# A transformer layer on eight cores: the projections are fed into the attention loop, and a pair of heads runs in the row halves of the tensor engine

## The chip, the cores and the metric

The kernel runs on the 8 cores of one Trainium2 chip. Each core has five engines: TensorE (PE, matrix products; its weight loads are listed as PEld), VectorE (DVE), ScalarE (ACT), GpSimd (POOL) and SyncE (SP, which issues DMAs). The metric is the time of the slowest core, in microseconds. Every core does the same amount of work: one batch item belongs to two cores, and each of them makes the output of one half of its 4096 tokens.

## The reference, cut to what matters

One layer: attention with a layer norm ahead of it and one behind, then a feed-forward network with routed and shared experts, iterated twice, again between two layer norms. The change concerns the attention and all that prepares it.

```python
x = x + _layernorm(attn(_layernorm(x)))          # x: 4 x 4096 x 1024
x = x + _layernorm(ffn(_layernorm(x)))

def attn(x, qkv_w, qkv_b, proj_w, proj_b):       # 16 heads of 64
    qkv = einsum('bsd,ed->bse', x, qkv_w) + qkv_b
    q, k, v = heads of qkv
    attn = softmax(einsum('bhqe,bhke->bhqk', q, k) / 8)
    out = einsum('bhqk,bhke->bhqe', attn, v)
    return einsum('bsd,ed->bse', out, proj_w) + proj_b
```

So a core needs the keys and values of all 4096 tokens of its batch item and the queries of its own 2048.

## The kernel before

The program is a row of blocks, with a barrier of all engines between two of them. In a block every engine has its own written-out list of instructions, and semaphores tie them together; nothing reorders them.

**First block** (`pre_*`). Tokens come in 8 chunks of 512, four tiles of 128 each. `stats` on DVE makes the mean and variance of a tile, `rstd` on ACT the root, `norm` on ACT the normalised tile in bf16 (`xn`), PE turns it by eight transposes, DVE copies it to `XnT` (`evac_tok`). The 24 tiles of the weights are turned the same way into `wT`. Then PE makes products in units of eight matmuls with 128 contracted rows and 512 columns, into banks 0 to 3 in turn: per chunk 8 units of keys, 8 of queries in the first four chunks, 8 of values. DVE takes out keys and values, ACT queries and the squares from which `sel_sum` makes the sums of squares per head, which go into a bound on the scores (row `C8`). Keys, queries and values are stored to DRAM (`s_kt`, `s_qt`, `s_v`).

**Second block** (`att_*`). One head at a time: `load_head` brings keys, queries and values of a head back. `scores(n)` makes three products (keys of a tile of 128 as weights with 64 rows and one more for the bound, 512 queries as moving columns) into three banks, ACT takes the exponential of the 1536 columns in one instruction (L755) into one of four buffers `Ab`, and `values(n)` makes three products of the values (128 rows, 64 columns and one of ones for the sum) with it, into banks 6 and 7. 2048 such units are 683 groups. When a block of 1024 queries is done, DVE copies the accumulators (L777), the sums go through DRAM to be spread (L615 to L619), and DVE scales (L783). Meanwhile POOL loads and scales the weights of the later blocks, behind waits. At the end PE turns the 8 tiles of the projection's weights and ACT copies them.

**Behind it** come a block with the output projection and the second norm (`head_*`, its first product is L836) and the feed-forward network (L1001 and on). The change doesn't touch either.

## Time and profile before

| | us |
|---|---|
| three timed runs | 2426.47, 2497.51, 2650.64 (median 2497.51) |
| profiled execution, its own time | 2418.26 |
| its span, slowest of 8 cores | 2416.7 (others from 2400.3) |
| PE busy | 2120.6 (88%) |
| ACT busy | 1637.3 (68%) |
| DVE busy | 1017.7 (42%) |
| POOL busy | 277.1 (11%) |
| mean granted TensorE clock, by core | 0.954 to 0.958 of 2.4 GHz |

Busy shares are means over stages with different limits. PE's busy time takes in the tail of each product, in which the next one already runs. The rows below are of the slowest core, core 0.

### The profile page before, as it was taken

Reading aid. Unit: us, or ns where it says so; the run is one execution under the profiler, and the core shown is the slowest. Engines: PE = TensorE matmul, PEld = TensorE weight load, DVE = VectorE, ACT = ScalarE, POOL = GpSimd, SP = SyncE. Lnnn points to the kernel's source line nnn. Section 1 sums busy time; section 2 is a strip of 40 time slices with the busy share of each in tenths; the row PEclk is TensorE's granted clock in tenths of the full one; section 3 lists DMA queues with packets and bytes.
Section 4 is the critical chain, followed back from the end, with each engine's and each line's share of the span. In section 5 each row is a group of like instructions: output and inputs, shape, how many; then the busy total and the mean of one; then the engine's idle time right before and its main releaser. Section 6 shows DMA issues by size and latency. Waiting matters only on the chain. (4 is left out here: it accounts for less than half of the span.)

```text
span 2416.7 us, 35587 instructions; the slowest of 8 cores (2400.3 to 2416.7 us)
## 1 busy us (share of the span) xinstructions
PE 2120.6 (88%) x11253; PEld 1053.9 (44%) x11344; DVE 1017.7 (42%) x1432; ACT 1637.3 (68%) x1832; POOL 277.1 (11%) x317
## 2 busy tenths in 40 slices
PE   4999996999999999999999865888979797989875
PEld 3444442444444444444444433463636363645533
DVE  6433652000001000001000566677595959596870
ACT  1344334999999999999999445656556556655542
POOL 1200000110011110000000230001121202021212
PEclk9999997999999999999999987989999999999988
DMA  8995754333332222222110471023545444363546
GB/s 183 136 161 100 131 73 101 72 75 84 84 78 62 62 62 45 49 45 45 32 32 10 138 244 58 18 80 111 170 140 166 140 131 160 113 200 105 184 157 209
DMA packets 192241, 256.42 MB, mean 106 GB/s; under 512 B 80112, under 2 KB 110832, under 8 KB 191040
## 3 DMA queue, kind: packets, MB, share of 16 engines
q1 hardware_dynamic: 143536, 216.67, 33.6%
q0 software_dynamic: 48528, 37.47, 9.7%
q8 instruction: 101, 1.65, 0.3%
q14 instruction: 76, 0.62, 0.1%
HBM read 228.18 MB, written 50.59 MB: 115 GB/s over the span
## 5 line engine op out<-in xcount | busy, mean ns | idle before, releaser
L755 ACT ACTIVATE Ab<-pf 128x1536 bf16<-128x1536 f32 (+1 forms) x683 | 922.8, 1525 | 21.2 <-PE pf L723 16.9
L706 PE MATMUL pf<-QTa,KTa 65*128 65x512 bf16 x2048 | 556.3, 380 | 29.7 <-DMA QTa<-C 17.6
L723 PE MATMUL pf<-Ab,Vb 128*65 128x512 bf16 x2048 | 554.6, 380 | 10.8 <-DVE Osb L777 10.8
L1257 ACT ACTIVATE T<-pf 128x512 f32<-128x512 f32 x480 | 261.5, 605 | 106.7 <-PE pf L1090 41.6
L723 PEld LDWEIGHTS pf<-Ab,Vb 128*65 128x65 bf16 x2048 | 226.1, 111 | 242.7 <-issue 23.8
L706 PEld LDWEIGHTS pf<-QTa,KTa 65*128 65x128 bf16 x2048 | 160.0, 96 | 336.4 <-issue 246.4
L777 DVE COPY Osb<-pf 65x1024 f32<-65x1024 f32 x32 | 39.1, 1221 | 601.3 <-PE pf L723 601.3
L1153 PE MATMUL pf<-ring,hrT 128*128 128x512 bf16 x510 | 137.8, 396 | 50.3 <-DMA ring<-s_fw 49.3
L394 PE MATMUL pf<-XnT,wT 128*128 128x512 bf16 x748 | 178.2, 382 | 3.3 <-DVE XnT L445 1.3
L1085 PE MATMUL pf<-CW,HL 128*128 128x512 bf16 x458 | 138.6, 412 | 19.5 <-ACT T L1257 17.5
L532 ACT ACTIVATE sqt<-Kst 128x512 bf16<-128x512 bf16 x64 | 40.3, 629 | 155.9 <-DVE Kst L470 144.3
L1090 PE MATMUL pf<-CW,HG 128*128 128x512 bf16 x466 | 134.6, 392 | 0.9
L1001 PE MATMUL pf<-intT,ring 128*128 128x256 bf16 x1024 | 116.2, 275 | 13.3 <-ACT intT L1227 8.4
L783 DVE TENSOR_TENSOR OT<-Osb,rb 64x1024 bf16<-64x1024 f32 x32 | 39.0, 1218 | 192.2 <-DMA rb<-s_rc 192.2
L397 PE MATMUL pf<-wT,XnT 128*128 128x512 bf16 x500 | 114.8, 379 | 1.7 <-DVE wT L445 1.3
L394 PEld LDWEIGHTS pf<-XnT,wT 128*128 128x128 bf16 x768 | 74.4, 98 | 87.8 <-issue 4.8
L1001 PEld LDWEIGHTS pf<-intT,ring 128*128 128x128 bf16 x1024 | 100.2, 99 | 27.6 <-issue 15.5
L1153 PEld LDWEIGHTS pf<-ring,hrT 128*128 128x128 bf16 x512 | 48.9, 99 | 121.6 <-issue 69.3
L1257 ACT ACT_TABLE_LOAD x64 | 82.1, 1283 | 14.9 <-PE pf L1082 14.0
L1597 POOL TENSOR_TENSOR FO<-FO,XB 128x1024 f32<-128x1024 f32 x16 | 70.7, 4420 | 154.1 <-ACT FO L1296 154.1
L1085 PEld LDWEIGHTS pf<-CW,HL 128*128 128x128 bf16 x480 | 48.5, 103 | 87.2 <-issue 42.8
L1210 ACT ACTIVATE hrT<-pf,fb_pp 128x256 bf16<-128x256 f32 x128 | 52.8, 471 | 48.3 <-PE pf L1001 48.2
(228 smaller groups left out, 2483.3 us busy)
## 6 DMA issues: line engine op xcount, KB each, us to landing
ring<-s_fw SPq DMA_DIRECT2D x384, 256.0 KB, 5.0
xt<-xb SPq DMA_DIRECT2D x32, 512.0 KB, 15.5
s_v<-Vst SPq DMA_DIRECT2D x8, 1040.0 KB, 15.7
Vb<-s_v SPq DMA_DIRECT2D x16, 520.0 KB, 7.6
s_kt<-Kst SPq DMA_DIRECT2D x8, 1024.0 KB, 9.4
KTa<-s_kt SPq DMA_DIRECT2D x16, 512.0 KB, 7.0
rb<-s_rc SPq DMA_DIRECT2D x32, 256.0 KB, 4.5
f2f<-fw SPq DMA_DIRECT2D x16, 512.0 KB, 6.6
```

The costliest lines, as they stand in the source:

```text
L394: mm = t.matmul(bank(u % 4), wTv[:, kc, e0:e0 + 128], XnTv[:, c & 1, kc, :], start=kc == 0, stop=kc == 7)
L397: mm = t.matmul(bank(u % 4), XnTv[:, c & 1, kc, (v // 2) * 128:(v // 2 + 1) * 128], wTv[:, kc, 2048 + (v % 2) * 512:2560 + (v % 2) * 512], ...
L706: mm = t.matmul(bank(u % 6), KTa[bi][0:65, kt * 128:(kt + 1) * 128], QTa[bi][0:65, q0:q0 + 512], start=True, stop=True)
L723: mm = t.matmul(bank(6 + hf)[0:65, :], Vbv[:, kt, :], Abuf[n % 4][:, u % 3 * 512:u % 3 * 512 + 512], start=kt == 0, stop=kt == 31)
L755: a.activation(out=Abuf[n % 4][:, 0:w], in_=bank(3 * (n % 2), 3)[:, 0:w], func=AF.Exp, scale=0.125) \
L1001: mm = t.matmul(ps, weights(kc), rhs[kc], start=kc == 0, stop=kc == last)
L1085: t.matmul(ps, HLv[it][:, c, tok], CWv[:, c, cols], start=c == 0, stop=False)
L1090: mm = t.matmul(ps, HGv[it][:, c, tok], CWv[:, c, cols], start=False, stop=c == 3)
L1153: mm = t.matmul(bank(4 + hf), hrTv[:, i, b * 128:(b + 1) * 128], ring[:, base + hf * 512:base + hf * 512 + 512], start=False, stop=i == 15)
L1210: a.activation(out=dst, in_=pf[0:parts, tile_at[n]:tile_at[n] + 256], func=AF.Gelu, bias=bias) \
L1257: a.activation(out=TS[slot][:, hf * 512:(hf + 1) * 512], in_=bank(n % 4), func=func) \
L1597: q.tensor_tensor(FO[B % 2], FO[B % 2], XB, ALU.add)
```

## The change

The two blocks become one. The first part of it still norms and turns all tokens, now into an `XnT` that holds all 4096 of them, but makes only the keys and queries of the first pair of heads and the values of the first two pairs. ACT, not DVE, copies the turned tiles out (`turned`), and `stats` runs a chunk ahead of the norms.

The attention goes pair by pair (`j`), 4 blocks of 512 queries, 32 tiles of 128 keys: 128 steps for a pair, 1024 in all. A step has two scores, one of each head, with the 64 rows of a head's keys in either row half of PE; one exponential over 1024 columns with a bias per partition (the bound, now one number for a pair and a query block, `nshift`); and four value products with 64 keys and 128 columns each (64 of values and 64 of ones), in two turns, between which the row halves change banks (`values_first`, `values_second`).

Into the steps of pair j the work for pair j + 1 is put: `units` lists it, and `spread` gives each unit of keys, queries or values two bundles of eight products with both halves (16 matmuls of 256 columns), at every second step. A unit uses banks 6 and 7 and begins when DVE has taken out the one before. Norm sums (`NK`, `NQ`) and weight tiles (`WK`, `WQ`, `WV`, in the last pair the projection's `P`) are units of one piece. Nothing of keys, queries and values goes through DRAM any more. The weights of the later blocks share their place with `XnT`, so POOL loads them when the last unit of the seventh pair is made.

```diff
-    def att_tensor(t):
-        def scores(n):
-            if n >= 2:
-                t.wait_ge(sem["a_exp"], n - 1)
-            for u in range(3 * n, min(3 * n + 3, NU)):
-                h, q0, kt = u // 128, (u // 64) % 2 * 1024 + u % 2 * 512, u // 2 % 32
-                bi, use = h & 1, h // 2 + 1
-                if u % 128 == 0:
-                    if h < 2:
-                        t.wait_ge(sem["v_kone"], h + 1)
-                    t.wait_ge(sem["d_K%d" % bi], 16 * use)
-                    t.wait_ge(sem["d_Q%d" % bi], 32 * use)
-                mm = t.matmul(bank(u % 6), KTa[bi][0:65, kt * 128:(kt + 1) * 128],
-                              QTa[bi][0:65, q0:q0 + 512], start=True, stop=True)
-            mm.then_inc(sem["t_qk"], 1)
...
-                mm = t.matmul(bank(6 + hf)[0:65, :], Vbv[:, kt, :], Abuf[n % 4][:, u % 3 * 512:u % 3 * 512 + 512],
-                              start=kt == 0, stop=kt == 31)
...
-    def att_scalar(a):
-        for n in range(NGR):
-            a.wait_ge(sem["t_qk"], n + 1)
-            if n >= 4:
-                a.wait_ge(sem["t_av"], n - 3)
-            w = 512 * min(3, NU - 3 * n)
-            a.activation(out=Abuf[n % 4][:, 0:w], in_=bank(3 * (n % 2), 3)[:, 0:w], func=AF.Exp, scale=0.125) \
-                .then_inc(sem["a_exp"], 1)
...
+    units, first_of, weight_order = [], [0], []
+
+    def queue_unit(kind, j, i):
+        if kind in ("WK", "WQ", "WV", "P"):
+            weight_order.append(len(units))
+        units.append((kind, j, i))
+
+    for c in range(8):
+        if c == 0:
+            queue_unit("WK", 0, 0)
+            queue_unit("WV", 0, 0)
+            queue_unit("WV", 1, 0)
+            queue_unit("WQ", 0, 0)
+        queue_unit("K", 0, c)
+        queue_unit("V", 0, 2 * c)
+        queue_unit("NK", 0, c)
+        if c < 4:
+            queue_unit("Q", 0, c)
+        queue_unit("V", 0, 2 * c + 1)
+        if c < 4:
+            queue_unit("NQ", 0, c)
+        first_of.append(len(units))
+    for j in range(7):
+        jv = j // 2 * 2 + 2
+        queue_unit("WK", j + 1, 0)
+        queue_unit("WQ", j + 1, 0)
+        for i in range(13):
+            if i < 12:
+                queue_unit("K" if i < 8 else "Q", j + 1, i % 8)
+            if i in (1, 2) and j % 2 == 0 and jv < 8:
+                queue_unit("WV", jv + i - 1, 0)
+            if 3 <= i < 11 and jv < 8:
+                queue_unit("V", jv, j % 2 * 8 + i - 3)
+            if i >= 1:
+                queue_unit("NK" if i <= 8 else "NQ", j + 1, (i - 1) % 8)
...
+    def spread(j):
+        at_step = 0
+        for n in range(first_of[8 + j], first_of[9 + j]):
+            for k in range(0, unit_pieces(n), 8):
+                fed[j, at_step] = (n, k, min(k + 8, unit_pieces(n)))
+                at_step += 2 if unit_pieces(n) > 1 else 1
+            if units[n][0] in ("NK", "NQ") and n + 1 < first_of[9 + j]:
...
+        def piece(n, k):
+            kind, j, i = units[n]
+            if k == 0 and n >= 1:
+                t.wait_ge(sem["v_e"], n)
...
+            elif kind in ("K", "Q"):
+                c0, kc = (0 if kind == "K" else 128), k % 8
+                if k == 8:
+                    t.wait_ge(sem["t_cr"], cross_no[n] + 1)
+                for r in range(2):
+                    s = (k // 8 + r) % 2
+                    mm = t.matmul((lo, hi)[s][:, 0:256], wkqv[64 * r:64 * r + 64, kc, c0:c0 + 128],
+                                  XnTv[64 * r:64 * r + 64, kc, i * 512 + s * 256:i * 512 + s * 256 + 256],
+                                  start=k == 0, stop=k == 15)
...
+        def scores(p):
+            j, qb, kt = p // 128, p // 32 % 4, p % 32
+            if p >= 2:
+                t.wait_ge(sem["a_exp"], p - 1)
+            if p % 128 == 0:
+                t.wait_ge(sem["v_e"], made(j))
+            for a in range(2):
+                mm = t.matmul(bank(2 * (p % 2) + a), Kp[j % 2][64 * a:64 * a + 64, kt * 128:(kt + 1) * 128],
+                              Qp[j % 2][64 * a:64 * a + 64, qb * 512:(qb + 1) * 512], start=True, stop=True)
+            mm.then_inc(sem["t_qk"], 1)
+
+        def values(p, turn):
+            j, kt = p // 128, p % 32
+            for r in range(2):
+                a = (p + turn + r) % 2
+                mm = t.matmul(bank(4 + a), Vpw[64 * r:64 * r + 64, j % 4, kt, 64 * a:64 * a + 128],
+                              Abuf[p % 4][64 * r:64 * r + 64, a * 512:(a + 1) * 512],
+                              start=kt == 0 and turn == 0, stop=kt == 31 and turn == 1)
+            return mm
+
+        def values_first(p):
+            t.wait_ge(sem["a_exp"], p + 1)
+            if p % 32 == 0 and p > 0:
+                t.wait_ge(sem["v_s"], p // 32)
+            values(p, 0).then_inc(sem["t_av1"], 1)
+
+        def values_second(p):
+            t.wait_ge(sem["t_av1"], p + 1)
+            values(p, 1).then_inc(sem["t_av"], 1)
+
...
+            t.wait_ge(sem["a_tr"], 4 * c + 4)
+            for i in range(4):
+                for n in quarter(c, i):
+                    for k in range(unit_pieces(n)):
+                        piece(n, k)
+                if c < 7:
+                    token_tile(4 * c + 4 + i)
+        t.wait_ge(sem["g_ones"], 4)
+        scores(0)
+        scores(1)
+        for p in range(NP):
+            if p % 32 != 0:
+                values_first(p)
+            if p + 2 < NP:
+                scores(p + 2)
+            if (p // 128, p % 128) in fed:
+                n, k0, k1 = fed[p // 128, p % 128]
+                for k in range(k0, k1):
+                    piece(n, k)
+            if p % 32 == 0:
+                values_first(p)
+            values_second(p)
...
+            norm(4 * c)
+            norm(4 * c + 1)
+            turned(4 * c)
+            norm(4 * c + 2)
+            turned(4 * c + 1)
+            norm(4 * c + 3)
+            turned(4 * c + 2)
+            if c < 7:
+                rstd(c + 1)
+            turned(4 * c + 3)
+        for p in range(NP):
+            if p % 128 == 0:
+                a.wait_ge(sem["g_ns"], p // 128 + 1)
+            a.wait_ge(sem["t_qk"], p + 1)
+            if p >= 4:
+                a.wait_ge(sem["t_av"], p - 3)
+            a.activation(out=Abuf[p % 4], in_=bank(2 * (p % 2), 2), func=AF.Exp, scale=0.125,
+                         bias=nshift[:, p // 32:p // 32 + 1]).then_inc(sem["a_exp"], 1)
...
+            elif kind in ("K", "Q"):
+                dst = (Kp if kind == "K" else Qp)[j % 2][:, i * 512:(i + 1) * 512]
+                bias = qkvb_pp[:, 8 + j:9 + j] if kind == "K" else qkvb_pp[:, j:j + 1]
+                v.tensor_scalar(dst.rearrange("p (b n) -> p b n", b=2), bank(6, 2).rearrange("p (b n) -> p b n", b=2)[:, :, 0:256], bias,
+                                None, ALU.add) \
+                    .then_inc(sem["v_e"], 1)
+                m = square_no[kind, j, i]
+                if m >= 2:
+                    v.wait_ge(sem["t_u"], square_sum[m - 2] + 1)
+                v.wait_ge(sem["v_e"], n + 1)
+                v.tensor_tensor(sqt[m % 2], dst, dst, ALU.mult).then_inc(sem["v_sq"], 1)
...
+        def lift(s):
+            v.wait_ge(sem["t_av"], 32 * (s + 1))
+            if s > 0:
+                v.wait_ge(sem["v_na"], 2 * s)
+            v.tensor_copy(Ssum, bank(4, 2)).then_inc(sem["v_s"], 1)
...
+        for p in range(NP):
+            if (p // 128, p % 128) in fed:
+                n, k0, k1 = fed[p // 128, p % 128]
+                if k1 == unit_pieces(n):
+                    unit(n)
+            if p >= 32 and p % 32 == 4:
+                invert(p // 32 - 1)
+            if p >= 32 and p % 32 == 13:
+                scale(p // 32 - 1)
+            if p >= 32 and p % 32 == 15:
+                place_out(p // 32 - 1)
+            if p % 32 == 31:
+                lift(p // 32)
+        invert(31)
+        scale(31)
+        place_out(31)
+        v.wait_ge(sem["a_sw"], 1)
+        v.tensor_scalar(swpp[:, 1:2], swpp[:, 0:1], -1.0, 1.0, ALU.mult, ALU.add)
 
```

PE's list in the attention, before: scores and values of one head in threes (names after the arrow: output, moving or stationary operands).

```order
265 L706 MATMUL pf<-QTa_99,KTa_97 128x512 x3
266 L723 MATMUL pf<-Ab_104,Vb_101 65x512 x3
267 L706 MATMUL pf<-QTa_99,KTa_97 128x512 x3
268 L723 MATMUL pf<-Ab_105,Vb_101 65x512 x3
269 L706 MATMUL pf<-QTa_99,KTa_97 128x512 x3
```

PE's list there now, in the first pair: `L538` are scores, `L546` values, `L503` a bundle for the next pair's keys.

```order
83 L538 MATMUL pf<-Qp_76,Kp_74 128x512 x2
84 L503 MATMUL pf<-XnT,wkq 128x256 x16
85 L546 MATMUL pf<-Ab_81,Vp 128x512 x2
86 L546 MATMUL pf<-Ab_82,Vp 128x512 x2
87 L538 MATMUL pf<-Qp_76,Kp_74 128x512 x2
88 L546 MATMUL pf<-Ab_82,Vp 128x512 x2
89 L546 MATMUL pf<-Ab_79,Vp 128x512 x2
90 L538 MATMUL pf<-Qp_76,Kp_74 128x512 x2
91 L503 MATMUL pf<-XnT,wkq 128x256 x16
```

Where three scores and three values stood in turn, a step has two scores and four values, and in every second one a bundle of 16 stands between the scores and the second values.

ACT's list at the end of a chunk of the first stage, before.

```order
29 L532 ACTIVATE sqt<-Kst 128x512 x5
30 L513 ACTIVATE rs<-mv,eps_pp 128x4
31 L515 ACTIVATE rs<-rs 128x4
32 L532 ACTIVATE sqt<-Kst 128x512 x2
33 L524 ACTIVATE xn<-xt,nm,rs 128x1024
```

And now.

```order
9 L600 ACTIVATE rs<-mv,eps_pp 128x4
10 L602 ACTIVATE rs<-rs 128x4
11 L617 ACTIVATE XnT<-pf 128x8x128
12 L611 ACTIVATE xn<-xt,nm,rs 128x1024 x2
13 L617 ACTIVATE XnT<-pf 128x8x128
```

The squares are gone from ACT, the copies of turned tiles are new, and the roots for the chunk after the next (rows 9 and 10) stand in front of the last copy of a chunk (row 11).

## Rows read from the trace of the kernel before

**Rows 1.** The page's first line

```profile
span 2416.7 us, 35587 instructions; the slowest of 8 cores (2400.3 to 2416.7 us)
```

**Rows 2.** Stretches of core 0: from:to, length, busy us (instructions), PEclk, DMA share, GB/s

```profile
0.00:44.20 44.20, 11.51 (x97) 9.66 (x99) 23.88 (x50) 6.53 (x7) 7.67 (x20) 1.00 0.88 173
44.20:376.00 331.80, 318.86 (x1694) 154.41 (x1726) 165.96 (x279) 122.75 (x177) 20.15 (x28) 1.00 0.78 122
376.00:394.90 18.90, 2.72 (x6) 0.73 (x6) 6.94 (x2) 1.26 (x1) 2.74 (x2) 0.52 0.85 161
394.90:1338.90 944.00, 921.18 (x4087) 385.18 (x4088) 81.90 (x93) 922.80 (x684) 70.17 (x59) 0.99 0.27 56
1338.90:1350.60 11.70, 5.02 (x69) 4.07 (x68) 2.64 (x3) 7.47 (x9) 0.00 (x0) 0.81 0.09 23
1350.60:2416.70 1066.10, 861.32 (x5303) 499.87 (x5358) 736.33 (x1005) 576.51 (x956) 176.43 (x208) 0.91 0.45 143
```

**Rows 3.** Groups by shape: xcount | busy us, mean ns | idle before, releasers

```profile
L755 ACT ACTIVATE Ab<-pf 128x1536 bf16<-128x1536 f32 x682 | 921.9, 1525 | 21.2 <-PE pf L723 16.9 <-PE pf L706 3.9
...
L723 PE MATMUL pf<-Ab,Vb 128*65 128x512 bf16 x2048 | 554.6, 380 | 10.8 <-DVE Osb L777 10.8
```

**Rows 4.** Order of time on PE in the loop: start us, us, instructions

```profile
1332.78 0.81 PE L706 MATMUL pf<-QTa,KTa 65*128 65x512 bf16 x3
1333.43 0.81 PE L723 MATMUL pf<-Ab,Vb 128*65 128x512 bf16 x3
1334.13 0.81 PE L706 MATMUL pf<-QTa,KTa 65*128 65x512 bf16 x3
```

**Rows 5.** Groups on ACT by shape at the loop's end

```profile
L755 ACT ACTIVATE Ab<-pf 128x1536 bf16<-128x1536 f32 x6 | 8.3, 1576 | 0.0
...
L755 ACT ACTIVATE Ab<-pf 128x1024 bf16<-128x1024 f32 x1 | 1.2, 1152 | 0.0
```

**Rows 6.** Order of time on ACT in the feed-forward part

```profile
1825.47 1.57 ACT L1210 ACTIVATE hrT<-pf,fb_pp 128x256 bf16<-128x256 f32 x4
...
1860.08 2.06 ACT L1257 ACTIVATE T<-pf 128x512 f32<-128x512 f32 x4
```

**Rows 7.** The two groups of these, by shape: busy us, mean ns

```profile
L1257 ACT ACTIVATE T<-pf 128x512 f32<-128x512 f32 x480 | 261.5, 605 | 106.7 <-PE pf L1090 41.6 <-DVE T L1504 27.3 <-PE pf L1086 25.2
...
L1210 ACT ACTIVATE hrT<-pf,fb_pp 128x256 bf16<-128x256 f32 x128 | 52.8, 471 | 48.3 <-PE pf L1001 48.2
```

**Rows 8.** Order of time on PE: short products, and weight loads with products of 128

```profile
1826.45 10.64 PE L1001 MATMUL pf<-intT,ring 128*128 128x256 bf16 x96 [0.61 <-ACT hrT L1210]
...
1339.40 2.52 PEld L745 LDWEIGHTS pf<-identb,pwst 128*128 128x128 bf16 x40
```

**Rows 9.** POOL's issues of the last weights, by shape

```profile
L685 POOL DMA_DIRECT2D ew1b<-ew x16 | 14.6, 910 | 215.6 <-DVE OT L783 186.4 <-issue 29.1
```

**Rows 10.** Groups of DVE and ACT in the first stage, by shape

```profile
L470 DVE TENSOR_SCALAR Kst<-pf,qkvb_pp 128x512 bf16<-128x512 f32 x64 | 46.8, 740 | 27.7 <-PE pf L394 26.1 <-remote 1.2
L477 DVE TENSOR_TENSOR Vst<-pf,vbc 128x512 bf16<-128x512 f32 x62 | 42.9, 693 | 74.2 <-PE pf L397 71.9 <-remote 2.2
L431 DVE BATCH_NORM_STATS2 bst<-xt 128x6 f32<-128x512 f32 x64 | 40.8, 679 | 0.2 <-issue 0.2
...
L524 ACT ACTIVATE xn<-xt,nm,rs 128x1024 bf16<-128x1024 f32 x32 | 39.2, 1232 | 44.9 <-PE pf L345 44.0 <-DVE nm L441 0.9
...
L491 DVE TENSOR_REDUCE km<-pf 16x1 f32<-16x512 f32 x8 | 5.4, 669 | 0.0
```

**Rows 11.** Order of time at the start

```profile
18.53 1.26 DVE L431 BATCH_NORM_STATS2 bst<-xt 128x6 f32<-128x512 f32 x2
```

**Rows 12.** Stretch with waits in the feed-forward part, PE alone

```profile
1880.00:1900.00 20.00, 16.22 (x64) 0.91 0.43 133
```

**Rows 13.** Order of time at the loop's end

```profile
1339.95 1.22 DVE L777 COPY Osb<-pf 65x1024 f32<-65x1024 f32 x1 [16.37 <-PE pf L723]
...
1350.64 3.04 PE L836 MATMUL pf<-projwT,OT 128*128 128x512 bf16 x8 [5.80 <-PEq L786]
```

838 lines of the change are left out of this document (361 added, 477 removed).

## The prediction

> **What bounds the kernel now.** I read the stretches first. The core's 2416.7 us [rows 1] fall into six of them [rows 2]: a first stage (0 to 376 us) that turns the weights and tokens and makes all keys, queries and values, a gap of 18.9 us in which the spilled heads come back, the attention loop of 944.0 us, a joint of 11.7 us, and the 1066.1 us behind it, which the change leaves as they are. In the table the reader is to see that two engines are full in the attention loop (PE 921 of 944 us, ACT 923 of 944) and one in the first stage (PE 319 of 332 us). The rest of this text is about which of these two columns sets the new loop.
>
> The groups by shape and the order of time say how the attention loop runs now: 682 exponentials over 1536 columns (and a last one of 1024), and 2048 value products of 512 columns beside as many scores [rows 3]. Three products begin at 1332.78, three at 1333.43, three more at 1334.13 [rows 4], so a product takes 0.65/3 = 0.216 us and a round of six 1.35 us, of which PE works 1.30. ACT has the same 1.35 us per round. One of its columns costs (1576 - 1152)/512 = 0.83 ns [rows 5]; 1536 of them are 1.27 us and 0.07 us is left between two. So both engines are nearly at their bound, and ACT is the tighter by 0.05 us.
>
> The profiled execution lasted 2418.3 us (its span and 1.6 us around it). The sum is made against that. The median of the three timed runs is 3% above it, 2497.5, the lowest 2426.5; what I give below is for an undisturbed run like the profiled one.
>
> **What the change does to the loop: ACT.** There are now 1024 exponentials of 1024 columns, and each takes a bias from a column of numbers, one per partition. No row shows such an exponential. Two rows bound its cost. Instructions over 512 columns without a bias: four in 2.06 us, one lasts 0.605, so (2.06 - 0.605)/3 = 0.485 us from one to the next, 0.06 above their columns (512 x 0.83 ns). GELU of 256 columns with a bias: four in 1.57 us, one lasts 0.471, so 0.366 us, 0.154 above their columns (0.212) [rows 6, 7]. A step then costs 0.85 + 0.06 = 0.91 us or 0.85 + 0.154 = 1.004 us. I take 1.004, since the second row is the one with a bias. 1024 x 1.004 = 1028 us, against 923 us now: shorter exponentials with a bias cost 105 us of ACT.
>
> **PE in the loop.** A step has two scores (one of each head of a pair, 64 rows each), and four value products (64 keys by 128 columns), six products of 512 columns in three pairs. The two of a pair lie in different row halves and write different banks. What a pair costs no row shows: the rows bound it by one product, 0.216 us (the halves side by side), and by two, 0.432 us. I take the lower end: the two share no rows, no operand partitions and no bank. Three pairs are 0.65 us. The weights of a product are loaded ahead: 40 loads with products of 128 columns behind them take 2.52 us, 0.063 us each; products of 256 columns come at 10.64/96 = 0.111 us [rows 8]. A pair of 256 columns thus lies between 0.111 and 2 x 0.063 = 0.126 us; I take the middle, 0.118. A bundle of eight pairs is 0.94 us (0.89 to 1.01).
>
> The order shows where they go: two steps with one bundle between. PE needs 2 x 0.65 + 0.94 = 2.24 us for them, ACT 2 x 1.004 = 2.008. In these stretches **PE is the bound**, by 0.232 us in every two steps, and with two score buffers ACT can't save work up for it. Written out for a start at 0: values and scores end at 0.43, the bundle at 1.37, second values 1.59, then values and scores of the next step 2.02; with 0.2 us of a product's tail and the hand-over its scores are there at 2.22, when ACT could have begun at 2.008. The six pair turns with values to make have 20 units of two bundles, the seventh 12: 6 x 40 + 24 = 264 bundles, 528 steps. The other 496 steps are ACT's (PE 0.65 plus at most a norm of 0.22 or eight weight turns of 0.50, at most 1.15 once and else under 1.004).
> The loop: 1028 + 264 x 0.232 = 1089 us.
> At the 31 changes of query block the values wait for the lift of the accumulators; it was 1.2 us of copying with ACT two steps ahead, and cost 0.35 us a time (10.8 us of PE, [rows 3]). I put 0.4 x 31 = 13 us. **Loop: 1102 us, against 944: +158.**
>
> DVE's new work there (eviction 0.74, square, maxima 1.2 us per unit) fits the two steps that lie between units; POOL's weight loads lie a step or more ahead of need, as there is one unit or more between. The late weights of the last stages can only be loaded once the turned tokens are dead, at step 73 of the seventh turn, 183 steps before the end; the last 16 loads wait for step 72 of the last turn and need 14.6 us of issuing [rows 9], with 56 steps left. I cost this at nothing; if that cover went, the end of the loop would wait for it one to one.
>
> **The first stage.** It keeps one pair's keys and queries and two pairs' values: 28 units of product work. Unlike now, all of them use banks 6 and 7, so PE and DVE take turns. A unit: 16 pairs x 0.118 = 1.9, a wait of 0.25 where the halves swap (the tail of a product, a quarter of a us) and 0.25 of tail and hand-over: 2.4 us. Evictions from [rows 10]: keys or queries 0.74; values in two copies of 256 columns, about 0.43 each (half the columns of 0.69 and the fixed part again); maxima over 1024 columns, 0.67 + 512 x 1.04 ns = 1.2. A chunk with queries: 4 x 2.4 + 2 x 0.4 (norms) + 2 x 0.74 + 2 x 0.86 + 2 x 1.2 + 6 hand-overs x 0.2 = 17.2 us; one without: 3 x 2.4 + 0.4 + 0.74 + 1.72 + 1.2 + 0.8 = 12.1. The token turns lie in the evictions' shadow.
> Then the chunk's end. On ACT, the copy of the last turned tile stands behind the root for a chunk further on, whose statistics are the last thing that DVE does in the chunk before, and PE's next chunk waits for that copy. Queued in a row: statistics 2 x 0.64 + 0.2 and a drain, 1.6; roots 0.6; copy 1.04; hand-overs: 3.4 us, in the first six chunks. So 4 x 20.6 + 2 x 15.5 + 2 x 12.1 = 138 us. Before it stands the start. Statistics of the first four tiles end at 19.8 us now (the fourth at 18.5 and 1.3), behind a fill of 7 us that goes; I put 16. Table and roots 2, four norms and three copies 8, the last weight turn and its eviction 2, then four more statistics 6.5 (they stand in front of the second root) and root and copy 2: 36.5 us (now the first product is at 44.2, [rows 2, 11]). With 1.5 us to the first exponential and 4 us for a clock that isn't always high (a stretch with PE at work for 16.2 of 20 us was granted 0.91, [rows 12]): first exponential at **180 us, against 394.9** [rows 2]: -215. The wait for DMA in the gap and the second load of keys, queries and values are gone with it.
>
> **The end.** Now it is 11.7 us from the loop's end to the projection [rows 2, 13], a chain of DMAs beside which the projection's weights are turned. Those turns are in the last pair's steps now. Two more issues and two more DVE passes make the chain 2.4 us longer: +2.4.
>
> **Sum:** -215 + 158 + 2.4 = -54.6, so 2418.3 - 54.6 = **2364 us**, 2.2% less. The first stage gives 215 us and the loop takes three quarters of it back.
>
> **Rivals.**
> *The halves overlap only in part; slower.* Everything in the loop's PE side hangs on what a pair costs. If pairs of 512 take x and those of 256 take 0.55x, two steps with a bundle cost 10.4x. At x = 0.235 the gain is gone (264 x 0.208 = 55); at 0.26 two steps are 2.70 us, the loop is 264 x 2.70 + 496 x 1.004 + 13 = 1224, and the time 2364 + 122 = 2486. For it: nothing in the profile shows two products at once. Against it: nothing that they share shows either. It decides from 9% on, so it gets 0.16.
> The Trainium skill, TensorE: Matmul & The Clock Gate, Part 3, gives 3.07 times for four row tiles. At that efficiency two halves would give 1.53 times, x = 0.282, and an estimate by that page of 2364 + 183 = 2547; the same part says that products in different row groups start about 4 ns apart, by which 2364 stands.
> *The halves don't overlap at all* (the change doesn't do what it says). Twelve products of 0.216 and 16 of 0.111 are 4.37 us for two steps, 264 x 4.37 + 496 x 1.30 + 31 for norms and changes = 1828 us, and 47 us more in the first stage: 2364 + 773 = 3137. 0.06.
> *The clock of a fuller array drops.* Now the scores fill 65 rows and the values 65 columns; afterwards all are filled. At 0.81, which the joint was granted [rows 2], two steps would take 2.24/0.81 = 2.77 us: 264 x 0.53 = +139, and 20 in the first stage: 2523. Against it: the first stage now has a filled array for 332 us on eight cores at a granted 1.00 [rows 2]. 0.04.
> The Trainium skill, same page, Part 1, says that three cores of a die at dense products bring the die to 13/16; these rows don't agree.
> *The bias costs nothing between exponentials.* Step 0.91: PE's stretches stay 264 x 2.24 = 591, the others 496 x 0.91 = 451, with 13 for the changes 1055: 2317. 0.10.
> *Turn-taking costs more*: DVE busy with an output block when a unit waits, weight tiles late, a first stage of 205 us: some 40 us more, 2404. 0.09.
>
> **How the numbers follow.** The forecast has 0.55; its own range is 2333 to 2398 (bundle 0.89 to 1.01: 14 us either way; start of attention 165 to 195). A measurement of this kernel tells about 2%, 2370 to 2466, from no change; of the forecast's 0.55, 0.35 lies below it and 0.20 within. Faster: 0.35 + 0.10 = 0.45. Within: 0.20 + 0.09 + 0.03 of the partly overlapping halves = 0.32. Slower: 0.13 + 0.06 + 0.04 = 0.23. The range reaches from just below the cheap bias to the priced partial overlap, 2310 to 2500; the full serial case and the dropped clock are left out.
>
> **What would show it.** Right: exponentials of 1024 columns 1.01 us apart where no bundle stands, two steps 2.24 us apart where one does; a first exponential near 180 us; PE starting both products of a pair within some 10 ns; the stretches behind the loop unchanged. Wrong: pairs over 0.235 us; a first stage with PE waiting for DVE longer than 1.5 us a unit; ACT waiting for POOL's shift at a new pair, or the loop's end waiting for POOL's loads.

## The result, and the profile after

The changed kernel took 2469.4 us (median of three runs, 2466.6 to 2476.6), the kernel before 2497.5 (2426.5 to 2650.6). The ratio of after to before is 1.020, with a 95% interval of 1.014 to 1.026: **slower**, by 1.4 to 2.6%. In some executions the granted clock of some cores is lower and the time some per cent longer, so every ratio here is from the others alone, while the medians are of all executions, and of the kernel under "One half of the array" there is no other. The forecast was 2364 us, 2.2% faster. The profiled execution took 2476.6 us, so 113 us are to be explained.

The page's first line of the changed kernel, which answers to [rows 1]:

```profile
span 2475.0 us, 50961 instructions; the slowest of 8 cores (2449.2 to 2475.0 us)
```

Its slowest core cut where its work changes: the first stage, the loop, the joint, and what lies behind (from:to, length, busy us and instructions by engine, granted clock, DMA share, GB/s). It answers to [rows 2]:

```profile
core 4: us, PE busy (x) PEld busy (x) DVE busy (x) ACT busy (x) POOL busy (x), PEclk, DMA share, GB/s
0.00:212.00 212.00, 112.53 (x1212) 78.85 (x1212) 91.39 (x188) 73.07 (x82) 13.46 (x21) 0.75 0.35 91
212.00:1400.50 1188.50, 1101.81 (x10754) 626.79 (x10752) 376.66 (x583) 1066.25 (x1025) 147.55 (x191) 0.99 0.22 36
1400.50:1415.20 14.70, 0.80 (x5) 0.39 (x6) 3.91 (x7) 1.44 (x2) 0.00 (x0) 0.58 0.09 19
1415.20:2475.00 1059.80, 858.10 (x5303) 499.23 (x5358) 736.45 (x1005) 576.87 (x956) 178.43 (x208) 0.92 0.44 144
```

Two stretches missed. Attention started at 212.0 us, not at 180, and the loop took 1188.5 us, not 1102. The joint (14.7 us, forecast 14.1) and what lies behind (1059.8 us, 6 less than before) are as foreseen. 32 + 86 + 1 - 6 = 113.

The costliest groups by line (busy, mean ns | idle before, and what ended it), to be set beside [rows 3]:

```profile
L640 ACT ACTIVATE Ab<-pf,nshift 128x1024 bf16<-128x1024 f32 x1024 | 1066.3, 1110 | 136.7 <-PE pf L538 133.0
L546 PE MATMUL pf<-Ab,Vp 64*128 64x512 bf16 x4096 | 709.0, 381 | 70.5 <-ACT Ab L640 21.3
```

The exponentials were kept waiting for scores for 133 us, 14.5 of them ahead of the first one. ScalarE's order of time inside the loop says where (start, length of the group, idle before it):

```profile
244.97 2.12 ACT L640 ACTIVATE Ab<-pf,nshift 128x1024 bf16<-128x1024 f32 x2 [0.16 <-PE pf L538]
247.25 2.12 ACT L640 ACTIVATE Ab<-pf,nshift 128x1024 bf16<-128x1024 f32 x2 [0.16 <-PE pf L538]
249.53 4.14 ACT L640 ACTIVATE Ab<-pf,nshift 128x1024 bf16<-128x1024 f32 x4 [0.16 <-PE pf L538]
254.07 2.12 ACT L640 ACTIVATE Ab<-pf,nshift 128x1024 bf16<-128x1024 f32 x2 [0.41 <-PE pf L538]
257.31 2.12 ACT L640 ACTIVATE Ab<-pf,nshift 128x1024 bf16<-128x1024 f32 x2 [1.12 <-PE pf L538]
...
1384.11 16.33 ACT L640 ACTIVATE Ab<-pf,nshift 128x1024 bf16<-128x1024 f32 x16
```

Three things are to be read here. Sixteen exponentials in a row without a wait take 16.33 us, and one lasts 1.11: (16.33 - 1.11)/15 = 1.015 us each (1.013 in longer rows). Two steps with a bundle are 247.25 - 244.97 = 2.28 us, of which ScalarE needs 2.03. The group of four holds one bundle and one unit's norms, and takes 4.54 us for 4.05 of work: 0.25 for the bundle and as much for the norms. At the change of block the two steps take 257.31 - 254.07 = 3.24.

PE in the same stretch (`L527` are the sums for the norms), and VectorE's readout of the sums at the change of block:

```profile
249.96 0.40 PE L527 MATMUL pf<-sqt,onesb 64*128 64x512 bf16 x2
...
250.79 0.39 PE L546 MATMUL pf<-Ab,Vp 64*128 64x512 bf16 x2 [0.22 <-ACT Ab L640]
...
252.22 1.05 PE L503 MATMUL pf<-XnT,wkq 64*128 64x256 bf16 x16
253.09 0.61 PE L546 MATMUL pf<-Ab,Vp 64*128 64x512 bf16 x4
253.53 0.40 PE L538 MATMUL pf<-Qp,Kp 64*128 64x512 bf16 x2
...
254.28 1.05 PE L503 MATMUL pf<-XnT,wkq 64*128 64x256 bf16 x16
255.72 1.22 PE L546 MATMUL pf<-Ab,Vp 64*128 64x512 bf16 x6 [0.39 <-DVE Ssum L724]
256.76 0.39 PE L538 MATMUL pf<-Qp,Kp 64*128 64x512 bf16 x2
```

```profile
254.35 1.23 DVE L724 COPY Ssum<-pf 128x1024 f32<-128x1024 f32 x1 [2.67 <-PE pf L546]
```

Sixteen products of 256 columns begin within 253.09 - 252.22 = 0.87 us, 0.109 us a pair; four of 512 columns within 0.44, 0.22 a pair. **The row halves do work side by side.** Behind the norms PE itself waits 0.22 us for an exponential, so in those steps it isn't the bound; the delay comes behind the next bundle, where ScalarE waits 0.41 us (at 254.07) and not the 0.16 that it waits from one bundle to the next. Behind the readout the value products wait, and the next scores (256.76) stand behind those.

### The profile page after: what moved, and what is told of

It is laid out like the page before. It is cut to its first block and busy times, and to the rows that moved or that the text cites. A ratio compares the mean times of both kernels' runs of the same rounds, so it can differ in the third digit from the quotient of the medians.

```text
span 2475.0 us, 50961 instructions; the slowest of 8 cores (2449.2 to 2475.0 us)
## 1 busy us (share of the span) xinstructions
PE 2073.2 (84%) x17271; PEld 1205.3 (49%) x17328; DVE 1208.4 (49%) x1783; ACT 1717.6 (69%) x2063; POOL 339.4 (14%) x420
## 5 line engine op out<-in xcount | busy, mean ns | idle before, releaser
L640 ACT ACTIVATE Ab<-pf,nshift 128x1024 bf16<-128x1024 f32 x1024 | 1066.3, 1110 | 136.7 <-PE pf L538 133.0
L546 PE MATMUL pf<-Ab,Vp 64*128 64x512 bf16 x4096 | 709.0, 381 | 70.5 <-ACT Ab L640 21.3
L546 PEld LDWEIGHTS pf<-Ab,Vp 64*128 64x128 bf16 x4096 | 247.5, 93 | 444.2 <-issue 423.4
L538 PE MATMUL pf<-Qp,Kp 64*128 64x512 bf16 x2048 | 406.7, 379 | 4.6 <-issue 1.7
L503 PE MATMUL pf<-XnT,wkq 64*128 64x256 bf16 x3072 | 219.6, 285 | 42.8 <-ACT XnT L617 34.5
L503 PEld LDWEIGHTS pf<-XnT,wkq 64*128 64x128 bf16 x3072 | 175.5, 99 | 81.9 <-issue 58.9
L516 PE MATMUL pf<-wv,XnT 64*128 64x256 bf16 x2048 | 141.0, 278 | 12.1 <-DVE km L710 5.1
L538 PEld LDWEIGHTS pf<-Qp,Kp 64*128 64x128 bf16 x2048 | 125.0, 93 | 48.0 <-issue 13.2
L516 PEld LDWEIGHTS pf<-wv,XnT 64*128 64x128 bf16 x2048 | 113.4, 96 | 31.6 <-issue 20.2
L710 DVE TENSOR_REDUCE km<-pf 128x2 f32<-128x1024 f32 x64 | 78.3, 1224 | 40.9 <-PE pf L527 40.5
```

The lines of the kernel that those rows point to most:

```text
L503: mm = t.matmul((lo, hi)[s][:, 0:256], wkqv[64 * r:64 * r + 64, kc, c0:c0 + 128], XnTv[64 * r:64 * r + 64, kc, i * 512 + s * 256:i * 512 + ...
L516: mm = t.matmul((lo, hi)[s][:, 0:256], XnTv[64 * r:64 * r + 64, kc, i * 256 + s * 128:i * 256 + s * 128 + 128], wvv[64 * r:64 * r + 64, kc ...
L538: mm = t.matmul(bank(2 * (p % 2) + a), Kp[j % 2][64 * a:64 * a + 64, kt * 128:(kt + 1) * 128], Qp[j % 2][64 * a:64 * a + 64, qb * 512:(qb ...
L546: mm = t.matmul(bank(4 + a), Vpw[64 * r:64 * r + 64, j % 4, kt, 64 * a:64 * a + 128], Abuf[p % 4][64 * r:64 * r + 64, a * 512:(a + 1) * 51 ...
L640: a.activation(out=Abuf[p % 4], in_=bank(2 * (p % 2), 2), func=AF.Exp, scale=0.125, bias=nshift[:, p // 32:p // 32 + 1]).then_inc(sem["a_e ...
L710: v.tensor_reduce(dst, bank(6, 2).rearrange("p (b n) -> p b n", b=2), AX.X, ALU.max).then_inc(sem["v_e"], 1)
```

## The experiments

Fifteen kernels ran. Two numbers are read from each trace: when attention starts and how long the loop is, from the first exponential's start to the last one's end, each as a mean over the eight cores. The changed kernel has 205.7 and 1182.5 us (1176.6 to 1188.5 by core). Kernels whose loop is the very same code gave 1178.6 (constants first) and 1176.7 (turned copy first), so a difference under some 7 us of the loop is not told here. Where there is a ratio, it is to the kernel before, with its interval.

| kernel | start | loop | us | ratio |
|---|---|---|---|---|
| after | 205.7 | 1182.5 | 2469 | 1.020 (1.014 to 1.026) |
| no feeding | 203.6 | 1085.9 | 2371 | none |
| no bias | 204.7 | 1154.3 | 2441 | none |
| one half of the array | 204.9 | 1992.4 | 3439 | none |
| constants first | 197.8 | 1178.6 | 2459, 2501 | none |
| five pieces, no gap | 204.2 | 1240.5 | 2527 | 1.045 (1.043 to 1.047) |
| scores ahead | 204.4 | 1174.1 | 2507 | 1.017 (1.015 to 1.019) |
| turned copy first | 185.9 | 1176.7 | 2450 | 1.013 (1.011 to 1.014) |
| those four together | 178.1 | 1230.3 | 2491 | 1.030 (1.028 to 1.032) |
| bundles, no gap | 204.1 | 1256.8 | 2545 | 1.052 (1.050 to 1.055) |
| even deal with gaps | 204.2 | 1171.8 | 2456 | 1.015 (1.012 to 1.018) |
| that and three more | 179.4 | 1171.5 | 2434 | 1.006 (1.004 to 1.008) |
| late reciprocal | 204.0 | 1173.6 | 2460 | 1.016 (1.015 to 1.018) |
| scores between turns | 203.2 | 1174.1 | 2510 | 1.018 (1.016 to 1.020) |
| even deal, late reciprocal | 204.9 | 1155.1 | 2441 | 1.009 (1.007 to 1.011) |
| all that gained | 177.9 | 1148.1 | 2409 | 0.996 (0.994 to 0.997) |

No feeding and no bias have one execution each, and constants first has two, too few for a ratio.

### No feeding

The loop's table of fed pieces is left empty but for the eight turns of the projection's weights in the last pair. The units of the pairs after the first are never made, their weights aren't loaded, and the later pairs' attention runs on the first pair's keys, queries and values. So the output differs, and the time is that of a loop without the projections.

> The loop without anything fed into it: all eight pairs use the first pair's keys, queries and one slot of values, and the units of pairs 1 to 7 are left out (so the output isn't the reference's). Theory A (the loop of the changed kernel is ACT's 1.013 us a step, plus 0.26 us for each of 264 bundles, plus about 1.1 us at each of the 31 changes of query block, plus a quarter of a us after each norm): the loop should take 1024 x 1.013 + 31 x 1.1 = 1071 us, 117 less than the 1188 measured. Rival B (the exponentials themselves run slower beside row halves, whatever is fed): it stays above 1120 us. Rival C (the changes of block cost only where a bundle stands in them): 1045 us.

Measured: 2371.1 us, loop 1085.9 (core 0: 1085.0, with PE busy for 961.4). The feeding, with its weight loads, costs the loop 1182.5 - 1085.9 = 97 us. Theory A's 1071 is the nearest of the three, and 15 too low; rival B falls. The same exponentials wait much less:

```profile
L621 ACT ACTIVATE Ab<-pf,nshift 128x1024 bf16<-128x1024 f32 x1024 | 1040.8, 1110 | 58.6 <-PE pf L519 55.6 <-PE pf L527 2.7
```

Without any feeding there are still 1086 us where the forecast's terms give 1028 + 13 = 1041: 9 of the difference are ScalarE's step (1.013 here too), and most of the rest stands at the changes of block, where ScalarE on core 4 waits 1.1 to 1.8 us each and PE waits 33 us in 31 times for the readout (core 0).

### No bias

The exponential loses its bias operand, so the shift that keeps it in range is left out, and a smaller scale keeps it in range in its place.

```diff
-            a.activation(out=Abuf[p % 4], in_=bank(2 * (p % 2), 2), func=AF.Exp, scale=0.125,
-                         bias=nshift[:, p // 32:p // 32 + 1]).then_inc(sem["a_exp"], 1)
+            a.activation(out=Abuf[p % 4], in_=bank(2 * (p % 2), 2), func=AF.Exp, scale=0.01).then_inc(sem["a_exp"], 1)
```

> The exponential of the loop without its bias column and with a smaller scale (0.01; so the output isn't the reference's); nothing else changes. Where only ACT is the bound (no bundle in the step, as in the last pair) steps should come 0.91 to 0.92 us apart instead of 1.013, if the bias is what costs 0.09 us; PE's two steps with a bundle stay at 2.28. Theory A then gives the last pair 128 steps x 0.09 = 12 us back and the whole loop only 0.09 x 496 = 45 us, since 528 steps belong to PE. Rival (the 0.16 us between exponentials has another cause, such as reading two banks): steps stay at 1.01.

```profile
1203.50 23.23 ACT L640 ACTIVATE Ab<-pf 128x1024 bf16<-128x1024 f32 x24 [1.29 <-PE pf L538]
```

One exponential lasts 1.02 us here and 1.11 with the bias, but in a row they follow each other every (23.23 - 1.02)/23 = 0.966 us, 0.048 less than with it, not 0.09. Over 1024 steps that is 49 us, and only 28 of them reach the loop, since PE sets the pace of the pairs with a bundle, which stay 2.28 us apart. The expectation had 45.

### One half of the array

All six products of a step take their operands from rows 0 to 63, so no two of them can be side by side, and other sums are computed. The value products are changed in the same way. The bundles stay as they are.

```diff
-                mm = t.matmul(bank(2 * (p % 2) + a), Kp[j % 2][64 * a:64 * a + 64, kt * 128:(kt + 1) * 128],
-                              Qp[j % 2][64 * a:64 * a + 64, qb * 512:(qb + 1) * 512], start=True, stop=True)
+                mm = t.matmul(bank(2 * (p % 2) + a), Kp[j % 2][0:64, kt * 128:(kt + 1) * 128],
+                              Qp[j % 2][0:64, qb * 512:(qb + 1) * 512], start=True, stop=True)
```

> Both scores and all four value products of a step read rows 0 to 63 and so use the same row half of PE (wrong data, so the output isn't the reference's); the bundles keep both halves. If the two halves really run side by side in the changed kernel, a step needs 6 x 0.216 = 1.30 us of PE instead of 0.65 and two steps with a bundle 2.59 + 0.87 = 3.46 instead of 2.28: loop 264 x 3.46 + 496 x 1.30 = 1558 us and more, the kernel some 370 us longer. Rival (the halves already run one after the other in part, so that the row half matters little): well under 200 us longer.

Measured: 3438.6 us, the loop 2153 us on core 0 and 1939 to 2074 on the others. The granted clock changed often, so only stretches at a known clock are read. PE by itself in its order of time (core 0), and two stretches of the same core:

```profile
824.28 1.02 PE L546 MATMUL pf<-Ab,Vp 64*128 64x512 bf16 x4
825.15 0.59 PE L538 MATMUL pf<-Qp,Kp 64*128 64x512 bf16 x2
825.58 1.02 PE L546 MATMUL pf<-Ab,Vp 64*128 64x512 bf16 x4
```

```profile
800.00:900.00 100.00, 99.22 (x748) 51.68 (x744) 26.00 (x42) 65.39 (x59) 0.00 (x0) 1.00 0.02 7
1200.00:1300.00 100.00, 99.85 (x367) 40.52 (x365) 13.42 (x20) 35.38 (x32) 16.85 (x22) 0.50 0.24 41
```

At a granted clock of 1.00 four products begin within 825.15 - 824.28 = 0.87 us, one each 0.216, and a bare step is 825.58 - 824.28 = 1.30 us. So the serial price is the one the forecast's rival named, and this kernel's miss has nothing to do with it. What nobody had priced is the second row: PE at work for 99.85 of 100 us was granted 0.50, half the clock, and every core has such stretches. Whether the edit brought them isn't shown. At a clock of 1.00 the loop would by an estimate have been some 455 us longer than the changed kernel's (264 pairs at 3.46 for 2.28 us, 496 steps at 1.30 for 1.01), and the mean was 810 longer; the rest is put down to such stretches.

### Constants first

POOL writes the constants of the identity and the selector ahead of its first two weight loads, not between them.

```diff
-        load_weights(0)
         g.iota(rowb, [[1, 128]], channel_multiplier=0, allow_small_or_imprecise_dtypes=True)
...
-        load_weights(1)
...
+        load_weights(0)
+        load_weights(1)
         load_weights(2)
```

> POOL makes all its index tiles before it issues the first weight load, instead of between the loads. The trace of the changed kernel has DVE waiting until 9.9 and again until 20.6 us for POOL's drains behind a load. Theory D (a drain behind a DMA issue takes some 8 us, and both stand in front of the first statistics): statistics start at about 12 us instead of 20.9, limited then by the tokens, and the first product of keys comes some 8 us earlier than 51.1. Rival (the tokens or the weights land late anyway): no change beyond 2 us.

In the changed kernel (core 4) VectorE waited twice for POOL, which was draining behind a load that it had issued; the first row is the identity's, the second the selector's, the third the first statistics:

```profile
9.91 0.29 DVE L655 TENSOR_TENSOR identf<-rowb,pidx 128x128 f32<-128x128 f32 x1 [8.12 <-POOLq L403]
...
20.63 0.35 DVE L660 TENSOR_SCALAR sselb<-sselb,pidx 128x512 bf16<-128x512 bf16 x1 [10.13 <-POOLq L408]
20.90 1.28 DVE L666 BATCH_NORM_STATS2 bst<-xt 128x6 f32<-128x512 f32 x2
```

With the constants first (core 0):

```profile
1.98 0.29 DVE L655 TENSOR_TENSOR identf<-rowb,pidx 128x128 f32<-128x128 f32 x1 [0.19 <-issue]
...
5.17 1.29 DVE L666 BATCH_NORM_STATS2 bst<-xt 128x6 f32<-128x512 f32 x2 [2.06 <-DMA xt<-xb]
```

The statistics start 16 us earlier, at 5 us and not at theory D's 12, the first key product 4 to 9 us earlier by core, 7 in the mean, where it had said 8, and attention 8 us earlier. The rest is not won: VectorE now waits 8.4 us for the third tile's tokens, whose statistics begin at 16.7 us, and PE up to 3.2 us for weights.

### Turned copy first

```diff
+            turned(4 * c + 3)
             if c < 7:
                 rstd(c + 1)
-            turned(4 * c + 3)
```

> In the first stage ScalarE does the last turned copy of a chunk ahead of the roots of the next chunk's norms, not behind them, as they wait for VectorE's stats; nothing else moves. Theory A (PE's idle of 4.1 us at the end of each chunk is that copy standing behind the roots, which wait for stats): the idle falls to 1 to 2 us in the chunks with queries and less in the others, PE's clock may rise earlier; the first exponential starts at 185 to 195 us and not at 212, program 2445 to 2460. Rival B (the stats themselves are late and whatever waits for the norms waits as long, so that the next chunk starts no earlier): first exponential 208 to 215, program as before within 5 us.

PE's first products of the keys of two chunks and what each waited, in the changed kernel (core 4):

```profile
75.03 1.89 PE L503 MATMUL pf<-XnT,wkq 64*128 64x256 bf16 x16 [4.39 <-ACT XnT L617]
...
99.06 3.73 PE L503 MATMUL pf<-XnT,wkq 64*128 64x256 bf16 x32 [4.10 <-ACT XnT L617]
```

and with the copy first (core 3):

```profile
69.23 3.55 PE L503 MATMUL pf<-XnT,wkq 64*128 64x256 bf16 x32 [1.37 <-ACT XnT L617]
...
89.51 1.89 PE L503 MATMUL pf<-XnT,wkq 64*128 64x256 bf16 x16 [1.37 <-ACT XnT L617]
```

PE waits 2.8 us less. A chunk with queries falls from 22.5 us to 20.3 on core 3 and from 24.0 to 20.1 on core 4, where the clock granted behind 50 us rose from 0.70 to 0.84 as well. Attention starts 20 us earlier. Theory A held in its numbers.

### Five pieces without a gap, and all four

A unit's 16 pairs go as 4, 4, 3, 3, 2 over five steps in a row, and the bare step behind the norms goes.

```diff
-            for k in range(0, unit_pieces(n), 8):
-                fed[j, at_step] = (n, k, min(k + 8, unit_pieces(n)))
-                at_step += 2 if unit_pieces(n) > 1 else 1
-            if units[n][0] in ("NK", "NQ") and n + 1 < first_of[9 + j]:
+            cuts = (0, 4, 8, 11, 14, 16) if unit_pieces(n) > 1 else (0, 1)
+            for k, k1 in zip(cuts, cuts[1:]):
+                fed[j, at_step] = (n, k, k1)
                 at_step += 1
```

> The loop's plan of feeding is changed and nothing else: a unit's sixteen pair products are dealt out as 4, 4, 3, 3, 2 over five steps in a row, not as 8 at every second step, and the empty step behind a unit's norms goes. Theory A (the loop is 1188 and not 944 because in a pair of steps with a bundle PE has more to do, 2.28 us, than the two exponentials take, 2.03, and the slack of the bare steps lies elsewhere and is not to be had): a step then holds at most 0.65 + 0.44 = 1.09 us on PE and 1.00 in the mean, against 1.013 on ACT, so most of the bundles' 67 us and of the norms' 21 goes, the loop comes to 1100 to 1130 us and the program to 2390 to 2420. Rival B (PE's load as a whole is the bound, or the switch between kinds of product costs by the switch, and there are now more of them): loop 1170 to 1200, program 2460 to 2490. Rival C (PE dense without a gap draws a lower granted clock): loop above 1200 and a granted clock below 0.95 in it.

It was slower by 58 us of loop. Rival C had named a loop above 1200, but by a lower clock, and the loop was granted 0.99 to 1.00. PE says what it waits for (core 0):

```profile
303.84 0.39 PE L526 MATMUL pf<-sqt,onesb 64*128 64x512 bf16 x2 [0.33 <-DVE Vp L705]
...
305.71 0.61 PE L502 MATMUL pf<-XnT,wkq 64*128 64x256 bf16 x8 [0.83 <-DVE km L709]
```

This kernel had changed two things, and the second was the bad one: the norms' maxima over 1024 columns take VectorE 1.22 us, the next unit may not write these banks before, and the bare step had been the cover. The kernel with all four edits carried the same fault.

> The three edits above and the one of the pool memory's issues (constants ahead of the weight loads) in one kernel. Theory A (they are separate costs): loop 1070 to 1100, first exponential 175 to 190, program 2330 to 2370, below both kernels. Rival B (PE's mean load per step of 1.00 to 1.01 us leaves nothing to give, so that a gain at the changes of block comes back as a wait in the steps after): loop 1110 to 1140, program 2380 to 2410.

It started attention at 178.1 us, 2 from the forecast's 180, and lost 48 us in the loop, for which both theories had a gain.

### The two halves of that edit apart

Bundles as they were, only the bare step behind the norms taken out:

```diff
-            if units[n][0] in ("NK", "NQ") and n + 1 < first_of[9 + j]:
-                at_step += 1
```

> The bundles stay eight products at every second step; only the bare step behind a unit's norms goes, one of the two things that the run with five smaller pieces changed at once. Theory A (that run was slower because the next unit's first product now waits for VectorE's maximum over the norms, 0.83 us each time, where a bare step hid it): 84 waits of 0.8 us, less the part of the bare step's own cost, so the loop is 40 to 60 us longer than the 1177 to 1188 of the changed kernel, 1220 to 1245, and most of PE's new idle is named as waiting for that maximum. Rival B (smaller pieces in a row are the cost, by the switches between kinds of product, and the gap costs 0.25 us each as read): loop 1155 to 1175.

The loop is 74 us longer, even more than expected. In ScalarE's row (core 6) the wait of 0.41 us has become one of 1.02:

```profile
306.12 2.12 ACT L638 ACTIVATE Ab<-pf,nshift 128x1024 bf16<-128x1024 f32 x2 [1.02 <-PE pf L536]
```

And PE's waits on core 4 between 210 and 1350 us (in total, times, longest): the two for the maxima of the norms of keys and queries, and the one for the readout of the sums:

```profile
PE pf L501 <- DVE km L708: 32.4, 56, 1.4
PE pf L501 <- DVE qm L708: 8.3, 14, 0.9
PE pf L544 <- DVE Ssum L722: 37.9, 28, 2.8
```

In the changed kernel the same waits are 1.2, 0 and 19.8 us. So the maxima now cost PE some 40 us and the readout 18 more, without a smaller piece anywhere: the pieces weren't the fault.

The even deal with the gap kept, and one behind each unit of values:

```diff
+            kind, _, i = units[n]
+            if unit_pieces(n) == 1:
+                cuts = (0, 1)
+            elif kind == "V" or i < 3:
+                cuts = (0, 4, 8, 12, 16)
+            else:
+                cuts = (0, 4, 8, 11, 14, 16)
+            for k, k1 in zip(cuts, cuts[1:]):
+                fed[j, at_step] = (n, k, k1)
+                at_step += 1
+            if kind in ("NK", "NQ") or kind == "V":
+                at_step += 1
```

> The other of the two things by itself: a unit's sixteen pair products as 4, 4, 4, 4 or 4, 4, 3, 3, 2 over steps in a row, with a bare step kept behind each unit's norms and one put behind each unit of values. Theory A (a step of up to 1.09 us of PE costs at most 0.08 us over ScalarE's 1.013, a bundle's pair of steps 0.25, and what waits for VectorE stays covered): per pass of 128 steps 14 units at 0.31, 6 at 0.2 and 8 handovers at 0.22, 7.3 us in place of 12.5, so the loop is some 36 us shorter, 1140 to 1155, program 2425 to 2440. Rival B (smaller pieces cost by the switch): loop 1185 to 1230.

The sign was right and the size was not: 11 us and not 36, and against 1176.7 us, the shortest loop of the unchanged code, it is 5, which is not told from nothing. Rival B's 1185 to 1230 falls. The trace has a wait in it that I had not foreseen, PE first and then VectorE (core 4):

```profile
366.30 0.61 PE L510 MATMUL pf<-XnT,wkq 64*128 64x256 bf16 x8 [4.51 <-DVE Kp L702]
```

```profile
365.30 0.20 DVE L737 RECIPROCAL rc<-dn 128x8 f32<-128x8 f32 x1 [8.17 <-DMA dn<-Ssum]
365.42 0.73 DVE L702 TENSOR_SCALAR Kp<-pf,qkvb_pp 128x512 bf16<-128x512 f32 x1
```

Four steps into a block VectorE's order has the reciprocal of the last block's denominators, and when these are late (8.17 us here), the eviction behind it is late too, and PE with it. That version with three of the earlier edits:

> The deal with gaps kept together with the scores ahead at a change of block, the turned copy first and the constants first. Theory A (they add: loop 36 and 7 shorter, first exponential at 178 and not 203 to 212): loop 1130 to 1150, program 2375 to 2405, faster than both kernels by 1 to 3%. Rival B (with less slack in the steps after a change of block the readout of the sums, 1.2 us in which PE can run only two steps ahead, costs more, as in the run with all four edits, where the loop was 4 us longer than with the five pieces alone): loop 1150 to 1170, program 2400 to 2425, no difference from the kernel before.

Loop 1171.5, ratio 1.006: still not faster than before, and the waits for the reciprocal (up to 5.5 us on core 4, one in most passes) were still there.

### The last two turns

The reciprocal at key tile 11 and not 4, the scaling and the placing eight steps later too:

```diff
-            if p >= 32 and p % 32 == 4:
+            if p >= 32 and p % 32 == 11:
                 invert(p // 32 - 1)
-            if p >= 32 and p % 32 == 13:
+            if p >= 32 and p % 32 == 21:
                 scale(p // 32 - 1)
-            if p >= 32 and p % 32 == 15:
+            if p >= 32 and p % 32 == 23:
```

> In VectorE's order of the loop the reciprocal of a block's denominators comes at key tile 11 and not 4, and the scaling and the placing eight steps later too; nothing else moves. Theory A (with the bundles, PE waits for VectorE's evictions, and at a pass's start the reciprocal, waiting up to 8 us for its denominators, stands ahead of one): the few waits of 2 to 3 us for the eviction of K or of a weight go (3 of them on core 4 of the changed kernel, 2 or 3 on the others); the loop is 3 to 8 us shorter than 1177 to 1188, program within 1% of the changed kernel. Rival B (those waits are the weight turns' own): no change.

The waits over 1.5 us inside the loop are gone but for its first steps; the loop is 9 us shorter, which is hardly more than what two traces of the same loop differ by.

At a change of block the scores of one step more ahead of the first values (and none in the step after):

```diff
             if p % 32 == 0:
+                if p > 0:
+                    scores(p + 3)
                 values_first(p)
```

> At a change of query block the scores of one more step are issued ahead of the block's first value products, which wait for VectorE to read out the banks of sums; PE's instructions are the same ones. Theory A (the change of block costs 1.1 us of ACT each because the next scores stand behind value products that wait for the banks): the gap at 31 changes falls from 1.1 to 0.2 or 0.3 us, loop 1188 to about 1160, program 2445 to 2455. Rival B (the gap is that of the banks' readout itself and the wait only moves): loop 1185 to 1195, no change of the program.

and between the two value turns:

```diff
             if p % 32 == 0:
                 values_first(p)
+                if p > 0:
+                    scores(p + 3)
```

> At a change of block the scores of one more step stand between the two value turns of the block's first step, not ahead of both. Theory A (what was left of the gap, 0.87 to 1.2 us, was that with the scores gone from the next step the second turn of values has to wait for the first to end): the gap falls to 0.3 to 0.6 us, the loop to 1160 to 1170. Rival B (the 1.2 us of the readout themselves are the gap): loop 1170 to 1180 as with the earlier order.

Neither gives the loop more than what the same code differs by: 1174.1 each, against 1176.7 to 1182.5. That is rival B's outcome for a loop with bundles, though the first rival B had put it at 1185 to 1195, and in the second the gap itself shrank as theory A said. In the first the gap is 0.8 to 1.2 us. In the second it is mostly down to 0.4 to 0.8, but several waits of 0.4 have come beside it, here at 281 to 288 us on core 4:

```profile
280.99 1.11 ACT L642 ACTIVATE Ab<-pf,nshift 128x1024 bf16<-128x1024 f32 x1 [0.51 <-PE pf L538]
282.50 1.11 ACT L642 ACTIVATE Ab<-pf,nshift 128x1024 bf16<-128x1024 f32 x1 [0.40 <-PE pf L538]
284.02 4.14 ACT L642 ACTIVATE Ab<-pf,nshift 128x1024 bf16<-128x1024 f32 x4 [0.41 <-PE pf L538]
```

The reading, which no run tests by itself: with bundles PE has no slack in which to catch up with what the readout cost it. The even deal has some, here in a second form, with four pieces for every unit and a bare step behind the later ones:

```diff
+            kind, _, i = units[n]
+            cuts = (0, 4, 8, 12, 16) if unit_pieces(n) > 1 else (0, 1)
...
+            if kind in ("NK", "NQ", "V") or (kind in ("K", "Q") and i > 2):
+                at_step += 1
```

> The even deal (4, 4, 4, 4 with a bare step behind it for the later units) with the late reciprocal. Theory A (the even deal gave 10 us and not 36 because in each pass one eviction stood behind the reciprocal for 1 to 5 us and each unit of values behind a unit of keys waited 0.36): loop 1140 to 1155, no wait over 2 us in it but for the first steps. Rival B (the even deal has nothing more to give): loop 1165 to 1175.

1155.1 us, 27 less than the changed kernel, where the even deal had given 11 and the late reciprocal 9. How much of the 7 beyond their sum is the second form's isn't told apart. And all that had gained:

> All the edits that gained: even deal, late reciprocal, scores ahead between the value turns, turned copy first, constants first. Theory A (they add: 1182 less 35 for the deal with the reciprocal and 15 for the changes of block; first exponential at 178): loop 1125 to 1140, program 2375 to 2400, 1 to 2% faster than the kernel before. Rival B (they overlap): loop 1150 to 1165, program 2405 to 2430, same as before.

Loop 1148.1, start 177.9, 2408.9 us (2407.2 to 2411.8), ratio 0.996 with an interval of 0.994 to 0.997. It is the only version whose interval lies below 1, by 0.4%, and it is 61 us below the changed kernel; it is less than theory A said, and rival B (the gains overlap) is the nearer. ScalarE on core 4 now:

```profile
261.38 12.74 ACT L644 ACTIVATE Ab<-pf,nshift 128x1024 bf16<-128x1024 f32 x12
274.29 5.30 ACT L644 ACTIVATE Ab<-pf,nshift 128x1024 bf16<-128x1024 f32 x5 [0.17 <-issue]
280.10 11.77 ACT L644 ACTIVATE Ab<-pf,nshift 128x1024 bf16<-128x1024 f32 x11 [0.51 <-PE pf L540]
292.16 1.11 ACT L644 ACTIVATE Ab<-pf,nshift 128x1024 bf16<-128x1024 f32 x1 [0.29 <-PE pf L540]
294.10 1.11 ACT L644 ACTIVATE Ab<-pf,nshift 128x1024 bf16<-128x1024 f32 x1 [0.82 <-PE pf L540]
```

In the rows of twelve a step is (12.74 - 1.11)/11 = 1.057 us and not 1.013: four pairs in a step are 0.65 + 0.44 = 1.09 us on PE, and there PE still sets the pace, by a little.

## Why the prediction was wrong

The direction was wrong. Two steps of the sum failed: the loop, where the steps without a bundle were called ScalarE's alone and a change of block was put at 0.4 us, and the first stage, where the start and a chunk's end were put too low. The mechanism behind most of the others held.

**Held.** A pair of products in two row halves costs one product (0.22 and 0.109 us measured, 0.216 and 0.118 put in), so the rivals on partial and absent overlap fall. The clock in the loop was granted at 0.99; that rival falls too. A pair of steps with a bundle took 2.28 us where I had 2.24, and was PE's; that it came so near is in part luck, as its products take 1.30 + 0.87 = 2.17 us and PE leaves 0.11 us between scores and values, where I had 0.94 for the bundle and nothing between. The joint came to 14.7 us for 14.1. The rival by which a bias costs nothing falls: taking the bias away won 0.048 us a step.

**The loop, +86 us on the profiled core.** ScalarE's step was 1.013 and not 1.004: 1024 x 0.009 = +9. The bundles cost 0.254 over ScalarE's two steps, not 0.232: 264 x 0.254 = 67 for 61, +6. The step that failed is the one that called the 496 other steps ScalarE's: 84 of them carry a unit's norms, and each cost 0.25, +21. In them PE's load is below ScalarE's, and on core 4 PE waits 19.9 us in 83 times for an exponential, but with two score buffers it can't run ahead, and the bundle that follows holds ScalarE up for 0.5 us and not 0.25. That this is the buffers' doing is argued from the order; no run had more of them. The second failed term is the change of block. I took 0.4 us from the loop before, where PE had slack behind it; now two steps take 3.24 us and not 2.28 where they are fed, and the wait is 1.12 where they are not. 31 x 1.05 = 33 for 13, +20. The remaining 30 were in no term of mine: the first steps of the loop (waits of 1.97, 1.00 and 0.75 us), the turns of the weights (0.2 us each in the last pair), and units that wait for VectorE while an output block's scaling waits for its DMA ahead of them (at 840 us ScalarE waited 3.1 us and then 2.6, at 992 us 1.9, core 4):

```profile
836.00 0.68 DVE L734 TENSOR_TENSOR Ssum<-Ssum,rb 64x512 f32<-64x512 f32 x1 [5.49 <-DMA rb<-s_rc]
...
837.44 0.75 DVE L695 TENSOR_SCALAR Kp<-pf,qkvb_pp 128x512 bf16<-128x512 f32 x1
```

How they divide was not measured; the run with the late reciprocal and scaling took 9 us off the loop, near the limit of what is told.
The kernel without feeding checks this from the other side: 97 us of the loop are the feeding's, for which the forecast had 61. That is 36 of the 81 us by which the mean loop missed. The other 45 are there without any feeding: 9 of ScalarE's step, and 36 of the changes of block for the most part, which cost some 1.5 us each there, where the account above has 1.05 for the fed loop. So both terms that failed are real, and where the 30 us belong stays open.

**The first stage, +32 us on the profiled core, +26 in the mean.** The start of the first key products was 51.1 us and not 36.5, +15: I had put the statistics' end at 16, and it was 26.8, as POOL's constants stood behind two loads. With the constants first they end at 19.3, held up by the third tile's tokens, and the start is 42.4 on the same core: the constants are 9 us of the 15, and tokens and weights stand in the rest. The four chunks with queries took 24.0 and not 20.6 us each, +13, and the last four with the step to the first exponential some 8 more than their 57. A chunk's end cost PE 4.1 to 4.4 us of wait for 3.4, and the clock was granted at 0.75 over the stage, for which I had put 4 us. The profiled core had the lowest clock of all (0.70 between 50 and 200 us, where six others had 0.81 to 0.85 and began attention at 202 to 206 us). Copy first, the chunk took 20.1 to 20.3; with the constants first too, attention began at 178 us. So 180 was what the work takes in a good order, and not what this order gives.

**What it comes to.** With the kernel before by its core 0 and the changed one by the mean of its cores, the change gains 395 - 206 = 189 us ahead of the loop and pays 1182 - 944 = 238 in it: 94 for ScalarE (1038 against 944: smaller exponentials with a bias), 97 for the feeding, and some 47 for the changes of block and the rest. The best version pays 204 and gains 217. Of what it still pays nearly half is ScalarE's 94, and no order of PE's takes that away.

## What to carry to other kernels

Work fed into a loop is not free because the mean load fits: price each step by its own sum and each handover by who must have finished, and ask what is late when the slack in between goes. A bare step in an order can be a cover for another engine, so take it out alone before taking it out with something else. In a shared queue look at what stands ahead of the short operation that others wait for: a reciprocal behind a DMA, a copy behind a root, or constants behind a load cost here more than the work they delayed.

## What the runs showed of the hardware

Two products in different row halves run fully side by side, also with their weights loaded in between: 0.109 us for a pair of 256 columns and 0.22 for one of 512, over a loop of 1188 us at a granted 0.99.
A bias of one number per partition lengthens a 1024-column exponential from 1.02 to 1.11 us, but the distance of two in a row only from 0.966 to 1.013 (the run without it had another scale, too).
A PE without a rest, with scores and values all in one row half, was granted 0.50 for stretches of the loop (99.85 of 100 us at work), after stretches at 1.00 with 99.22 of 100; in the changed kernel, with both halves filled and PE at work for 94.8 of 100 us (700 to 800 us, core 4), it was 1.00. What makes the difference wasn't tried.
A drain on POOL that stood behind a load it had issued held VectorE for 8.12 and 10.13 us; ahead of the loads it cost 0.19.
The Trainium skill, TensorE: Matmul & The Clock Gate, Part 3, says that products in different row groups start about 4 ns apart; pairs of 512 columns at 0.22 us, the price of one product, agree with it. The 3.07 times that it gives for four row tiles, by which the prediction estimated 1.53 times for two halves, did not carry over: here it was 2 times.
